# Split-precision Strassen matmul: rings of four half-size pieces, a seventh slot per operand, earlier loads, inner sums spread over the positions

**Trace summary.** The page is one execution under the profiler, slowest core; times in us unless marked ns, Lnnn a source line. Parts: engine busy times, 40 slices in busy tenths (PEclk is TensorE's granted clock), DMA queues, the critical chain, the costliest instruction groups (busy, mean ns, idle before and its releaser), DMA issues.

```text
span 2174.2 us, 23245 instructions
## 1 busy us (share of the span) xinstructions
PE 2147.9 (99%) x9428; PEld 1774.8 (82%) x9428; DVE 1778.1 (82%) x1344; ACT 1112.3 (51%) x1113; POOL 174.9 (8%) x227
## 2 busy tenths in 40 slices
PE   9899999999999999999999999999999999999999
PEld 7778888888888888888887888888888888788887
DVE  7578789889877988988886798889888778888987
ACT  5544564464754445544575445556536544345442
POOL 0100101100000000000011011010101101101100
PEclk9999999999999999999999999999999999999999
DMA  7967997997874758674799699886958889989873
GB/s 285 292 236 238 307 284 214 297 331 222 277 248 171 237 179 265 174 208 159 227 298 325 245 276 321 262 214 194 258 192 249 289 247 291 301 240 228 219 191 78
DMA packets 74410, 531.07 MB, mean 244 GB/s; under 512 B 8512, under 2 KB 8512, under 8 KB 10048
## 3 DMA queue, kind: packets, MB, share of 16 engines
q0 software_dynamic: 32112, 233.85, 45.6%
q1 hardware_dynamic: 41040, 294.14, 34.5%
q10 hardware_dynamic: 1152, 1.60, 0.2%
HBM read 370.17 MB, written 159.38 MB: 244 GB/s over the span
## 4 chain that ended last, share of the span: by engine, by line
PE 89%; DMA 4%; DVE 3%; issue 2%; ACT 0%; SPq 0%; POOL 0%; DVEq 0%; POOLq 0%; ACTq 0%
PE ps L805 44%; PE ps L822 15%; PE ps L823 15%; PE ps L824 15%; DMA f_sum<-a_raw 3%; DMA w_raw<-w_enc 1%; DVE w_lo L642 1%; DVE a_lo L634 1%; DMA a_raw<-f_raw 1%; DVE quarter L726 0%; DMA a_raw<-f_sum 0%; DVE a_raw L680 0%; DVE a_raw L678 0%; ACT a_raw L599 0%; DVE w_raw L694 0%
## 5 line engine op out<-in xcount | busy, mean ns | idle before, releaser
L554 ACT ACTIVATE a_hi<-a_raw 128x1024 fp32r<-128x1024 f32 x390 | 412.8, 1059 | 767.7 <-PE ps L805 391.1
L634 DVE TENSOR_TENSOR a_lo<-a_raw,a_hi 128x1024 fp32r<-128x1024 f32 x390 | 475.3, 1219 | 297.2 <-ACT a_hi L554 297.0
L822 PE MATMUL ps<-a_hi,w_hi 128*128 128x512 f32 x1560 | 608.0, 390 | 5.6 <-DVE w_lo L642 5.5
L823 PE MATMUL ps<-a_lo,w_hi 128*128 128x512 f32 x1560 | 607.6, 389 | 0.0
L824 PE MATMUL ps<-a_hi,w_lo 128*128 128x512 f32 x1560 | 607.5, 389 | 0.0
L642 DVE TENSOR_TENSOR w_lo<-w_raw,w_hi 128x1024 fp32r<-128x1024 f32 x390 | 475.0, 1218 | 27.4 <-ACT w_hi L557 27.4
L557 ACT ACTIVATE w_hi<-w_raw 128x1024 fp32r<-128x1024 f32 x390 | 408.4, 1047 | 154.9 <-DVE w_raw L701 63.6
L726 DVE TENSOR_TENSOR quarter<-ps,quarter 128x1024 f32<-128x1024 f32 x326 | 387.0, 1216 | 39.2 <-PE ps L824 39.2
L805 PE MATMUL ps<-a_hi,w_hi 128*128 128x512 f32 x1560 | 388.1, 391 | 15.8 <-issue 15.8
L805 PE MATMUL ps<-a_lo,w_hi 128*128 128x512 f32 x1560 | 386.5, 390 | 0.0
L805 PE MATMUL ps<-a_hi,w_lo 128*128 128x512 f32 x1560 | 385.3, 389 | 0.0
(11 more groups left out here) (37 smaller groups left out, 715.1 us busy)
## 6 DMA issues: line engine op xcount, KB each, us to landing
w_raw<-w_dec SPq DMA_DIRECT2D x40, 1024.0 KB, 14.3
w_raw<-w_enc SPq DMA_DIRECT2D x39, 1024.0 KB, 13.1
w_raw<-w_enc POOLq DMA_DIRECT2D x32, 1024.0 KB, 11.8
w_sum<-w_raw POOLq DMA_DIRECT2D x32, 1024.0 KB, 16.1
w_raw<-w_sum SPq DMA_DIRECT2D x32, 1024.0 KB, 10.2
f_raw<-quarter SPq DMA_DIRECT2D x32, 1024.0 KB, 13.2
a_raw<-f_raw SPq DMA_DIRECT2D x32, 1024.0 KB, 9.6
a_raw<-f_raw POOLq DMA_DIRECT2D x32, 1024.0 KB, 13.3
```

The costliest lines, as they stand in the source:

```text
L554: act.activation(a_hi[:, r, :], slot(0, u, A_OF[pos])[:, cols], ACT.Copy).then_inc(a_hi_made, 1)
L634: dve.tensor_tensor(a_lo[:, r, :], slot(0, u, A_OF[pos])[:, cols], a_hi[:, r, :].bitcast(f32), ALU.subtract).then_inc(a_split, 1)
L822: pe.matmul(bank, w_hi[:, r, w], a_hi[:, r, x], start=False, stop=False, skip_group_check=True)
L823: pe.matmul(bank, w_hi[:, r, w], a_lo[:, r, x], start=False, stop=False, skip_group_check=True)
```

**Starting point.**

- span of the profiled execution: 2174.2 us (its own time 2176.03 us)
- PE busy: 2147.9 us (99%), 9428 matmuls
- VectorE busy: 1778.1 us (82%)
- ScalarE busy: 1112.3 us (51%)
- DMA: 531.07 MB, mean 244 GB/s
- one inner sum on VectorE, 128x2048: 2.28 us
- one negation on ScalarE, 128x2048: 1.91 us
- one PSUM move on VectorE, 128x1024: 1.22 us, two a product
- PE, 300 to 600 us: 300.00 us busy, 1326 matmuls in the record
- chain that ended last: PE 89%, DMA 4%, DVE 3%, issue 2%

**Reference program.**

```
x:     (2048, 2, 1024) f32     W_enc: (2, 1024, 4096)     W_dec: (2, 4096, 1024)
f     = relu(einsum('bld,ldf->bf', x, W_enc) + b_enc)      # (2048, 4096)
x_hat = einsum('bf,lfd->bld', f, W_dec) + b_dec            # (2048, 2, 1024)
```

**Patch.** Ring entries hold 512 columns in place of 1024, and there are four in place of three; the rounding on ScalarE and the remainder on VectorE so become twice as many instructions of half the size, and TensorE works piece by piece, with no special code for the first product. Each side gets a seventh raw slot, and the rotation of the slots changes. At position 0 SyncE now loads five blocks of the next outer (x 11 and 12; W 11, 12 and 21) where it loaded three; the other three are loaded at position 3. The order of negations, term adds and keeps follows. The two inner sums of a position, which stood close together, are put one in the middle of a position's remainder pieces and one behind them. The diff, cut to its core:

```diff
-A_SLOTS, W_SLOTS, RING = 6, 6, 3
+A_SLOTS, W_SLOTS, RING = 7, 7, 4
 
 WARM_UP = 20
 
@@ -116,14 +115,16 @@
 def slots_of():
 
     a, w = [], []
-    now = {"11": 0, "12": 1, "21": 2, "22": 3, "G": 4, "spare": 5}
+    now = {"11": 0, "12": 1, "21": 2, "22": 3, "G": 4, "spare0": 5, "spare1": 6}
     for u in range(OUTERS):
         a.append(now)
-        now = {"11": now["spare"], "21": now["21"], "12": now["G"], "22": now["11"], "G": now["22"], "spare": now["12"]}
-    now = {"11": 0, "21": 1, "12": 2, "22": 3, "spare0": 4, "spare1": 5}
+        now = {"11": now["spare0"], "12": now["spare1"], "21": now["21"], "22": now["G"], "G": now["22"],
+               "spare0": now["11"], "spare1": now["12"]}
+    now = {"11": 0, "21": 1, "12": 2, "22": 3, "spare0": 4, "spare1": 5, "spare2": 6}
     for u in range(OUTERS):
         w.append(now)
-        now = {"11": now["spare0"], "12": now["spare1"], "22": now["12"], "21": now["11"], "spare0": now["22"], "spare1": now["21"]}
+        now = {"11": now["spare0"], "12": now["spare1"], "21": now["spare2"], "22": now["12"],
+               "spare0": now["11"], "spare1": now["21"], "spare2": now["22"]}
...
-NEG_AT = {(0, "11"): (-1, 2), (1, "11"): (-1, 3), (1, "12"): (-1, 4), (0, "21"): (-1, 7),
-          (0, "12"): (-1, 8), (1, "22"): (-1, 9), (0, "22"): (-1, 10), (1, "21"): (-1, 11)}
-
-NEG_ORDER = sorted(((u + NEG_AT[side, b][0]) * 2 * POSITIONS + NEG_AT[side, b][1] + 3 * (u == 1 and NEG_AT[side, b][1] < 5), list(NEG_AT).index((side, b)), u, side, b)
+NEG_AT = {(0, "11"): (-1, 2), (1, "11"): (-1, 3), (1, "12"): (-1, 4), (0, "12"): (-1, 5), (1, "21"): (-1, 6),
+          (0, "21"): (-1, 7), (1, "22"): (-1, 9), (0, "22"): (-1, 10)}
+
+NEG_ORDER = sorted(((u + NEG_AT[side, b][0]) * 2 * POSITIONS + NEG_AT[side, b][1] + (u == 1 and 2 < NEG_AT[side, b][1] < 7), list(NEG_AT).index((side, b)), u, side, b)
                    for u in range(OUTERS) for side, b in NEG_AT if recipe(u, side)[1][1])
 NEG_COUNT = {(u, side, b): i + 1 for i, (_, _, u, side, b) in enumerate(NEG_ORDER)}
...
-        a_hi = sb("a_hi", [P, RING, HALF], f32r)
-        a_lo = sb("a_lo", [P, RING, HALF], f32r)
-        w_hi = sb("w_hi", [P, RING, HALF], f32r)
-        w_lo = sb("w_lo", [P, RING, HALF], f32r)
+        a_hi = sb("a_hi", [P, RING, N], f32r)
+        a_lo = sb("a_lo", [P, RING, N], f32r)
+        w_hi = sb("w_hi", [P, RING, N], f32r)
...
                     if u >= 1 and v < OUTERS:
-                        sp.wait_ge(a_split, chunks(u - 1, 6))
-                        sp.wait_ge(w_split, chunks(u - 1, 6))
+                        sp.wait_ge(a_split, pieces(u - 1, 6))
+                        sp.wait_ge(w_split, pieces(u - 1, 6))
                     load(v, 0, "11")
                     load(v, 1, "11")
                     load(v, 1, "12")
+                    load(v, 0, "12")
+                    load(v, 1, "21")
                 if pos == 3 and v < OUTERS:
                     sp.wait_ge(a_summed, SUMS_EACH * u + S4)
-                    sp.wait_ge(a_split, chunks(u, 2))
+                    sp.wait_ge(a_split, pieces(u, 2))
                     load(v, 0, "21")
-                    sp.wait_ge(a_split, chunks(u, 3))
-                    load(v, 0, "12")
-                    sp.wait_ge(w_split, chunks(u, 3))
+                    sp.wait_ge(w_split, pieces(u, 3))
                     load(v, 1, "22")
-                if pos == 4 and v < OUTERS:
-                    sp.wait_ge(a_split, chunks(u, 4))
+                    sp.wait_ge(a_split, pieces(u, 3))
                     load(v, 0, "22")
-                    sp.wait_ge(w_split, chunks(u, 4))
-                    load(v, 1, "21")
                 for job in OUTPUT_AT.get(step - 1, []):
                     if job[1] in (FINISH, STORE, SPILL):
                         store(*job)
                 if step == PRODUCTS - 5:
-                    sp.wait_ge(a_split, chunks(OUTERS - 2, 6))
+                    sp.wait_ge(a_split, pieces(OUTERS - 2, 6))
...
                 if pos == 2:
                     add_term(v, 1, "12")
+                    add_term(v, 0, "12")
                 if pos == 3:
+                    add_term(v, 1, "21")
                     keep(v, 0, "11")
                     keep(v, 1, "11")
                     add_term(v, 0, "21")
                 if pos == 4:
-                    add_term(v, 0, "12")
                     keep(v, 1, "12")
+                    keep(v, 0, "12")
+                    keep(v, 1, "21")
                 if pos == 5:
                     add_term(v, 1, "22")
                     add_term(v, 0, "22")
-                    add_term(v, 1, "21")
                     keep(v, 0, "21")
                 if pos == 6:
-                    keep(v, 0, "12")
                     keep(v, 1, "22")
                 if pos == 0 and u > 0:
                     keep(u, 0, "22")
-                    keep(u, 1, "21")
...
 
-            def make_hi(q, c):
+            def make_hi(q, k):
                 u, pos = divmod(q, POSITIONS)
-                t = 2 * q + c
+                t = KT * q + k
                 r = t % RING
-                cols = slice(c * HALF, (c + 1) * HALF)
+                cols = slice(k * N, (k + 1) * N)
                 if t >= RING:
                     act.wait_ge(tiles_done, tile_done(t - RING, NT - 1))
-                if c == 0:
+                if q == 0 and k < KT - 1:
+                    act.wait_ge(piece_loaded[0][k], 16)
+                elif q == 0 or k == 0:
                     wait_operand_a(u, pos)
                 act.activation(a_hi[:, r, :], slot(0, u, A_OF[pos])[:, cols], ACT.Copy).then_inc(a_hi_made, 1)
-                if c == 0:
+                if q == 0 and k < KT - 1:
+                    act.wait_ge(piece_loaded[1][k], 16)
+                elif q == 0 or k == 0:
                     wait_operand_w(u, pos)
                 act.activation(w_hi[:, r, :], slot(1, u, W_OF[pos])[:, cols], ACT.Copy).then_inc(w_hi_made, 1)
...
             for step in range(STEPS):
-                if step == 0:
-                    make_hi_first(0)
-                elif step < PRODUCTS:
-                    make_hi(step, 0)
-                negations(2 * step - 1)
-                if step == 0:
-                    make_hi_first(1)
-                elif step < PRODUCTS:
-                    make_hi(step, 1)
+                for k in range(KT):
+                    if k == KT // 2:
+                        negations(2 * step - 1)
+                    if step < PRODUCTS:
+                        make_hi(step, k)
...
         def _(dve):
-            def make_lo_a(q, c):
+            def make_lo(q, k):
                 u, pos = divmod(q, POSITIONS)
-                t = 2 * q + c
+                t = KT * q + k
                 r = t % RING
-                cols = slice(c * HALF, (c + 1) * HALF)
+                cols = slice(k * N, (k + 1) * N)
                 dve.wait_ge(a_hi_made, t + 1)
                 dve.tensor_tensor(a_lo[:, r, :], slot(0, u, A_OF[pos])[:, cols], a_hi[:, r, :].bitcast(f32), ALU.subtract).then_inc(a_split, 1)
-
-            def make_lo_w(q, c):
-                u, pos = divmod(q, POSITIONS)
-                t = 2 * q + c
-                r = t % RING
-                cols = slice(c * HALF, (c + 1) * HALF)
                 dve.wait_ge(w_hi_made, t + 1)
                 dve.tensor_tensor(w_lo[:, r, :], slot(1, u, W_OF[pos])[:, cols], w_hi[:, r, :].bitcast(f32), ALU.subtract).then_inc(w_split, 1)
-
-            def make_lo_first(c):
-                for h in range(KT // 2):
-                    k = c * (KT // 2) + h
-                    at, cols = slice(h * N, (h + 1) * N), slice(k * N, (k + 1) * N)
-                    for side, hi, lo, made, split in ((0, a_hi, a_lo, a_hi_made, a_split), (1, w_hi, w_lo, w_hi_made, w_split)):
-                        dve.wait_ge(made if h else piece_hi[side], c + 1)
-                        dve.tensor_tensor(lo[:, c, at], raw[side][:, 0, cols], hi[:, c, at].bitcast(f32), ALU.subtract).then_inc(split if h else piece_lo[side], 1)
...
+            def t2(u):
+                b11, b12 = slot(1, u, "11"), slot(1, u, "12")
+                wait_kept(dve, 1, u, "11")
+                dve.wait_ge(w_summed, SUMS_EACH * u + T3)
+                dve.wait_ge(w_split, pieces(u, 0))
+                dve.tensor_tensor(b11, b12, b11, ALU.add).then_inc(w_summed, 1)
+
+            def t4(u):
+                b11, b21 = slot(1, u, "11"), slot(1, u, "21")
+                wait_kept(dve, 1, u, "21")
+                dve.wait_ge(w_summed, SUMS_EACH * u + T2)
+                dve.wait_ge(w_split, pieces(u, 2))
+                dve.tensor_tensor(b21, b21, b11, ALU.subtract).then_inc(w_summed, 1)
+
+            def t1(u):
+                b11, b22 = slot(1, u, "11"), slot(1, u, "22")
+                dve.wait_ge(w_summed, SUMS_EACH * u + T4)
+                dve.tensor_tensor(b11, b22, b11, ALU.subtract).then_inc(w_summed, 1)
+
+            def first_sum(u, pos):
+
```

(168 more changed lines are left out.)

14 lines of the change are left out of this document (2 added, 12 removed).

**Estimate beforehand.** TensorE was taken to set the time nearly everywhere, its matmuls unchanged, so only gaps and slow stretches count. 13 - 2 + 2 + 2 = about 15 us saved gave 2161 us, 8 times in 10 between 2152 and 2184 us.

**Effect.** The edit cost 1.0% of the run time.

The changed kernel took 2198.51 us (median of 6 runs, 2195.78 to 2203.04) against 2176.31 us for the kernel before in the same comparison: ratio 1.0105, interval 1.0094 to 1.0116. By that ratio it is 1.05% slower where 0.7% faster was forecast. The profiled run took 2196.11 us, its span is 2193.0 us.

The account below looks back on a forecast made before the run.

Parts of the forecast that it names:

- the 10.6 us gap: At the second outer TensorE stood 10.6 us behind ScalarE's 18.3 us wait for W 21; loading it earlier should remove this.
- the slow clock: Granted clock of 0.90 over 100 to 150 us, costing roughly 4 us; most should go, 13 us together with the gap.
- x 22, now last, may leave 2: Deduction from the 13 us gain: x 22, now last, may leave 2 us of it unsaved.
- Smaller pieces and spread sums: Between 20 and 40 us TensorE lacked 2.9 us and ran at 0.91; about 2 us should be saved there.
- VectorE lives off its lead: At positions 0 to 3 VectorE needs up to 12.5 us a product against TensorE's 10.9; a 6.3 us lead should just hold.
- The strongest way to the other side: Shorter ring empty at position 3 or 4 in most outers, 28 us or more, about 2190 us; slower by over 0.2%: 0.16.
- 2 us hoped for from later gaps behind DMA: Gaps behind DMA later in the run were hoped to shrink by 2 us.
- The burst of five loads: At position 0, W 21 and x 12 load some 40 us earlier, as part of the 13 us gain.

**Why the forecast was wrong.**

**The main cause of the 1.05%.** The change lets GpSimd issue the DRAM copies ("keeps") of the blocks x 12 and W 21 early. They now stand ahead of two DMAs for which VectorE waits before its next sums: the DMA that adds the second term to W 22, which the sum T3 reads, and the copy of x 21, a block which the sum S2 overwrites. With the copies of x 12 and W 21 moved back to the end of the outer, and nothing else, the kernel took 2166.9 us instead of 2198.5, and was 0.4% faster than the kernel before. With them right behind the copy of x 21 it took 2168.0 us; just ahead of it, 2202.8 us. The path is: GpSimd's queue, then T3 and S2 on VectorE, then what stands behind them in VectorE's order, then TensorE. At the third pass this is a remainder: TensorE idled 9.3 us between 1140 and 1220 us (3.2 before) and ran at a mean granted clock of 0.94 there (1.00 before). At the fourth it is a PSUM move, for which TensorE waited 9.5 us.

**"The change adds the second term of W 21 before the keeps, and that takes away the 10.6 us gap and most of the slow clock, 13 us; x 22, now last, may leave 2."** This is the step that failed. It followed the block that had been late and did not follow the order of the whole queue. The wait for W 21 did vanish, but T3 then waited 13.7 us for W 22 and S2 6.4 us for the copy of x 21. TensorE lost 10.2 us there, and the granted clock over 100 to 150 us stayed at 0.90. The same order also made gaps at the third and fourth pass, which the forecast did not look at: 8.6 us lost at the second outer of the third pass and 12.3 us at the second to fourth of the fourth. The size of the gain was nearer once the order was mended: with the two copies late the second outer gained 9.0 us, where 13 - 2 = 11 us were forecast, and the granted clock was 0.97. Two more traces with these copies out of the way gave 6.8 and 7.6 us.

**"Smaller pieces and spread sums save about 2 us around the first sums."** Not settled. In the trace of the changed kernel the first outer ended 2.17 us sooner, TensorE idled 1.4 us between 20 and 40 us instead of 2.9, and the granted clock stayed at 1.00 instead of 0.91. But in a trace of the same kernel with two loads written further down in SyncE's program, and issued in the same burst as ever, TensorE idled 2.8 us at a clock of 0.91, and the first outer ended 0.3 us later than before. Over the eight traces of the changed kernel and its variants the first outer ended between 2.4 us sooner and 0.3 us later.

**"VectorE lives off its lead, and it should just hold."** Right where all blocks are there in time: from the third outer to the thirteenth the two kernels kept their distance, and VectorE still waited 275 us in all for ScalarE. But the shorter lead seems not to be free where a DMA is late. With the loads, terms and copies in the old order and only the rings, slots and sums changed, the kernel took 2182.5 us, 0.30% slower than before; the late W 21 held TensorE for 14.2 us instead of 10.6. Whether the ring or the sum amid its pieces does this was not tried.

**"The strongest way to the other side is that the shorter ring runs empty in most outers, about 2190 us."** Its time came near the truth, its mechanism did not occur: most outers lost nothing. The loss sits at three places, around the second outer of the first, third and fourth pass: 1.6, 8.6 and 12.3 us against the kernel before, and 10.6, 9.1 and 10.4 us against the same kernel with the two copies late.

**"2 us hoped for from later gaps behind DMA."** This term had no reason given, and it was wrong in sign: the later gaps grew, by 20.9 us. With the two copies late it was too hopeful too: that kernel was 9.5 us ahead at the end of the second outer, 10.8 at outer 21 and 7.7 at outer 27. Against this, the end of the kernel, which the forecast left out, became 1.7 us shorter.

**The burst of five loads**, which the forecast counted as gain alone, has a price. With two of the five held until S2 was past, and the copies still early, the kernel took 2190.2 us, some 8 us less. With the five loads left and the copies late it was 2166.9 us, so the burst did not keep that kernel from being faster than the one before. Whether holding loads would gain anything once the copies are late was not tried.

**What to carry to other kernels.**

When a transfer is moved earlier, list everything that stands behind it in the same queue, and find the first compute instruction that waits for each. A copy out that nobody reads for a whole stage belongs behind every transfer that the next sum needs, and also behind the copy that frees a buffer to be overwritten: with the copy that frees the buffer ahead of two others, and not behind them, the kernel took 34.8 us less here, 1.6%. Where an issuing engine waits in program order, "moving" an instruction to a later step delays nothing unless a wait stands before it: look in the trace at when it was issued.

**What the runs showed of the hardware that was not expected.**

- The keep (the copy to DRAM) of x 21 took 31.5 us from issue to landing with the keeps of x 12 and W 21 ahead of it and 23.4 us with them behind it, all of 1 MB and all issued by GpSimd, about 4 us for each one ahead. This agrees with the Trainium skill, "DMA: Bandwidth & Descriptors": its section "SWDGE vs HWDGE vs iDMA" says that GpSimd's path has only one queue allocated, and its section "Two DMAs through the same engine are not ordered" that within one queue of one DMA engine descriptors start in order. The profile, too, shows a single queue of GpSimd's (q0).
- Where SyncE's queue (q1) and GpSimd's (q0) both had work, the DMA engines took packets from them about one for one. From 1155 to 1160 us of the changed kernel GpSimd's queue ran alone with 161 packets, 1.18 MB. From 1165 to 1170 us, with the five loads in SyncE's queue:

```profile
q0 software_dynamic: 146, 1.07, 50.4%
q1 hardware_dynamic: 145, 1.06, 50.1%
```

- Loads from SyncE's queue delay GpSimd's copies. With two of five 1 MB loads held back, S2 started 27.0 us after the issue of the keep of x 21 instead of 31.7. The same page of the Trainium skill, section "Issuing engines are not separate DMA queues", says that DMAs of different issuers run on the same 16 engines and interleave; the trace agrees.
- Half-size instructions were cheaper than their durations say. One remainder of 512 columns takes 684 ns, but in a row they start 0.60 us apart, so two cost 1.20 us of the engine's time, against 1.13 to 1.14 us for one of 1024 columns in the trace of the kernel before. Going to half the size thus cost VectorE about 0.07 us for each 1024 columns and not the 2 x 0.68 - 1.22 = 0.14 us that the means give.
